# Moving the image products of a graph and mixture-of-experts kernel, and packing its slot one-hots in pairs

## The chip, the cores and the metric

The kernel runs on one core of a Trainium2 chip. A core has a matrix engine (TensorE, PE in the rows; PEld is its weight load), a vector engine (VectorE, DVE), a scalar engine (ScalarE, ACT), a general one (GpSimd, POOL) and a queue engine that issues most transfers (SyncE, SP). They run side by side and wait for each other by semaphores; sixteen DMA engines move data between the chip's memory and the core. The metric is the time of one execution on the device, in microseconds (us), the median of several.

## The reference

A batch of N = 1536 rows of D = 512 numbers goes through four layers, each added to its input: a graph layer with attention over the 36 regions of one image, a mixture of 8 experts of which each row takes 2, a second graph layer, and a small table of shifts. The change touches the first two.

```python
# layer 0, graph part; h is the normalized x, all nodes belong to image 0
img_proj = img_feats @ Wi + bi                      # 36 x 256
logits = (tanh((h @ Wf + bf)[:, None] + img_proj) @ Wa)[..., 0] + ba[0]
att = softmax(logits, axis=1)                       # 1536 x 36
img = att @ img_feats                               # 36 regions of 1024 numbers
h1 = h @ Wn + bn
msg = segment_sum(h1[src], dst) + img @ Wim + bim   # 49152 edges
x = x + relu(concat([msg, h1]) @ Wap + bap)
# layer 0, experts; xf is the normalized x
gate_vals, idx = top_k(xf @ router_w, 2)
gates = softmax(gate_vals)
for e in range(8):
    y = layernorm(xf + relu(xf @ w1[e] + b1[e]) @ w2[e] + b2[e]) * gamma[e] + beta[e]
    out = out + where(idx == e, gates, 0).sum(-1) * y
```

## The kernel before

The code gives each engine one stream of instructions, written out by hand, in the order in which they run; nothing reorders them. What sets the order around the change is that text and the semaphores in it. SyncE issues its transfers in the order of its text, and one queue serves them in that order. Rows are handled in 12 blocks of 128 (NB), or 3 spans of 512 (NJ).

**Stage one** (0 to about 60 us). SyncE issues x in three transfers (L403), wf, the edges, small vectors, img, wi (L412), wim (L413), wn, wap (L415), and more. VectorE takes statistics of a span, ScalarE normalizes it (L937), TensorE turns its blocks (L558, 128x128 each) and multiplies the span by wf (L590, 8 products of 512 columns, 16 records), ScalarE copies the results out of the sums (L933). Ahead of the third span's product TensorE computes the image projection wi x img (L580: 16 products of 36 columns, 32 records), and behind it the image product wim x img (L598: 32 products of 36 columns, 64 records) into bank 6. Then comes a one-column product (L604), whose result VectorE turns into a flag (L1277).

**Stage two** (about 60 to 199 us) runs two jobs side by side. ScalarE makes 72 tanh tiles (L975, one for each of 36 regions r and 2 halves m). VectorE builds 0/1 rows for the edges (L1249, for 8 chunks of edges at a time) and adds finished count windows (L1259, 96 of them). TensorE takes a step n = 2r + m for each tanh tile: the tile's logits (L619, 4 products), then 5 or 6 edge chunks (L631). Between the first two tanh tiles and the third, ScalarE waits for the image product and copies it to ctx_T. Behind the last step ScalarE copies the logits out, TensorE turns them (L672) and multiplies ctx_T by the upper half of wap (L679, img_out; it waits for bim in ctx_T's last column, L1328, copied by VectorE behind its counts), then h1 = wn x h (L688). VectorE goes on with the softmax, adds img_out (L1342) and reduces all counts (L1345).

**Routing** (about 431 to 464 us). VectorE ranks experts, gets each row's two slots, and builds one-hots of the slot's low part (L1467, lo_oh, 128 wide) and high part (L1465 and L1469, hi_oh) for all 12 blocks. TensorE multiplies them (L786, weights lo_oh), VectorE adds up the token list tok (L1485 to L1487), and GpSimd gathers the rows of each chunk of tokens with it (L508). Between the one-hots and tok stand the chunks' expert numbers (L1472 to L1476) and four copies and differences of gates (L1478, L1481, gate_r). SyncE issues w1's last part, b2 and gamma (L444 to L446). ScalarE waits for w1 and copies two experts' weights (take_w1), then the turned gates; TensorE multiplies gates by beta (L803), turns the first gathered rows (L816) and starts the experts (L829, L839). GpSimd needs gamma only in scale(0), behind the first finished expert rows.

## Time and profile before

| | us |
|---|---|
| median of three runs (807.12 to 809.04) | 808.5 |
| the profiled execution | 806.22 |
| its span in the trace | 804.3 |
| PE busy | 697.8 (87%) |
| DVE busy | 494.4 (61%) |
| ACT busy | 310.2 (39%) |
| POOL busy | 144.2 (18%) |

The span runs from the first to the last instruction in the trace; 1.9 us of the profiled execution lie outside it. Busy shares are means over stages with different limits, so the stage has to be looked at. The granted clock of TensorE is given as a share of 2.4 GHz: 1.00 or 0.50 (1.2 GHz), or a mean of the two in a stretch that holds a change.

### The profile page before, as it was taken

Reading aid. Unit: us, or ns where it says so; the run is one execution under the profiler, and the core shown is the slowest. Engines: PE = TensorE matmul, PEld = TensorE weight load, DVE = VectorE, ACT = ScalarE, POOL = GpSimd, SP = SyncE. Lnnn points to the kernel's source line nnn. Section 1 sums busy time; section 2 is a strip of 40 time slices with the busy share of each in tenths; the row PEclk is TensorE's granted clock in tenths of the full one; section 3 lists DMA queues with packets and bytes.
Section 4 is the critical chain, followed back from the end, with each engine's and each line's share of the span. In section 5 each row is a group of like instructions: output and inputs, shape, how many; then the busy total and the mean of one; then the engine's idle time right before and its main releaser. Section 6 shows DMA issues by size and latency. Waiting matters only on the chain.

```text
span 804.3 us, 11025 instructions
## 1 busy us (share of the span) xinstructions
PE 697.8 (87%) x3294; PEld 404.4 (50%) x3295; DVE 494.4 (61%) x1218; ACT 310.2 (39%) x413; POOL 144.2 (18%) x135
## 2 busy tenths in 40 slices
PE   3899888887999999999997399999990899999980
PEld 2573323332345456666665266766760444666660
DVE  4219999998890222311334658888884881476876
ACT  4529888882123112211221145555540443122310
POOL 5000000000000000000000138888865700000000
PEclk9979999999999999999998589999995899999995
DMA  8600000001200000000005933333425800000102
GB/s 313 215 0 1 2 1 1 1 1 65 95 0 27 0 1 21 21 13 27 26 27 194 401 119 111 130 121 114 131 79 185 287 26 1 1 1 1 53 1 104
DMA packets 29584, 58.67 MB, mean 73 GB/s; under 512 B 3586, under 2 KB 9602, under 8 KB 29283
## 3 DMA queue, kind: packets, MB, share of 16 engines
q1 hardware_dynamic: 23410, 40.49, 13.9%
q0 software_dynamic: 4400, 14.42, 5.9%
q10 hardware_dynamic: 1728, 3.15, 1.0%
q8 instruction: 29, 0.48, 0.2%
q14 instruction: 17, 0.13, 0.1%
HBM read 43.63 MB, written 14.42 MB: 72 GB/s over the span
## 4 chain that ended last, share of the span: by engine, by line
PE 53%; DVE 22%; issue 12%; DVEq 7%; DMA 3%; ACT 3%; POOLq 0%
PE ps L725 6%; DVEq L1255 5%; PE ps L878 5%; PE ps L688 5%; PE ps L711 5%; PE ps L892 5%; PE ps L739 4%; PE ps L738 4%; DVE e_mv L1515 4%; PE ps L910 3%; PE ps L909 3%; DVE counts L1259 3%; PE ps L590 3%; DVE work L1501 3%; DVE e_stats L1503 3%
## 5 line engine op out<-in xcount | busy, mean ns | idle before, releaser
L975 ACT ACTIVATE arena<-arena,img_bias 128x1536 f32<-128x1536 f32 x72 | 111.3, 1573 | 17.3 <-PE ps L619 15.5
L508 POOL DMA_INDIRECT work<-tokens_dram,tok x24 | 24.5, 1020 | 451.0 <-DVE tok L1487 443.1
L933 ACT ACTIVATE work_r<-counts 128x1536 fp32r<-128x1536 uint16 x24 | 35.5, 1482 | 132.7 <-PE ps L739 74.9
L631 PE MATMUL ps<-arena 128*128 128x288 bf16 x384 | 65.4, 292 | 17.1 <-DVE counts L1259 16.3
L829 PEld LDWEIGHTS ps<-work,arena 128*128 128x128 f32 x496 | 59.4, 196 | 27.5 <-issue 23.0
L631 PEld LDWEIGHTS ps<-arena 128*128 128x128 bf16 x384 | 30.6, 98 | 78.3 <-DVE arena L1249 38.4
L829 PE MATMUL ps<-work,arena 128*128 128x128 f32 x496 | 64.0, 284 | 6.3 <-issue 5.5
L1428 DVE SCALAR_TENSOR_TENSOR arena<-ps,arena 128x512 f32<-128x512 f32 x12 | 8.3, 692 | 95.7 <-PE ps L739 95.7
L1249 DVE TENSOR_TENSOR arena<-arena,win 128x2304 bf16<-128x2304 int16 x48 | 64.8, 1351 | 0.0
L619 PE MATMUL ps<-arena,work 128*32 128x384 f32 x576 | 62.1, 504 | 0.3 <-DVE loose L1277 0.3
L738 PE MATMUL ps<-rows_hi,work_r 128*128 128x512 f32 x144 | 61.1, 424 | 0.0
L909 PE MATMUL ps<-rows_hi,work_r 128*128 128x512 f32 x144 | 60.5, 420 | 0.0
L839 PE MATMUL ps<-arena,work 128*128 x124 | 58.4, 594 | 0.0
L739 PE MATMUL ps<-rows_lo,work_r 128*128 128x512 f32 x144 | 56.2, 391 | 0.0
L910 PE MATMUL ps<-rows_lo,work_r 128*128 128x512 f32 x144 | 56.1, 389 | 0.0
L558 PE MATMUL ps<-ident,arena 128*128 128x128 f32 x144 | 22.7, 300 | 37.5 <-issue 23.2
L725 PE MATMUL ps<-arena 128*128 128x512 f32 x96 | 49.3, 661 | 0.0
L1259 DVE TENSOR_TENSOR counts<-counts,ps 128x288 f32 x96 | 43.4, 452 | 7.6 <-DVE counts L1259 1.5
L878 PE MATMUL ps<-arena 128*128 128x512 f32 x96 | 44.5, 609 | 0.0
L892 PE MATMUL ps<-arena 128*128 128x512 f32 x96 | 43.0, 592 | 0.0
L933 ACT ACTIVATE arena<-ps 128x512 f32<-128x512 f32 (+1 forms) x44 | 24.5, 587 | 47.8 <-PE ps L590 19.4
L558 PEld LDWEIGHTS ps<-ident,arena 128*128 128x128 f32 x144 | 18.9, 155 | 46.0 <-issue 30.6
(239 smaller groups left out, 1160.7 us busy)
## 6 DMA issues: line engine op xcount, KB each, us to landing
expert_rows_dram<-work SPq DMA_DIRECT2D x31, 256.0 KB, 2.0
arena<-in_x_dram SPq DMA_DIRECT2D x6, 1024.0 KB, 8.2
arena<-in_w_dram SPq DMA_DIRECT2D x1, 4096.0 KB, 19.8
tokens_dram<-arena ACTq DMA_DIRECT2D x12, 256.0 KB, 2.0
out_dram<-arena SPq DMA_DIRECT2D x3, 1024.0 KB, 4.3
arena<-in_wim_dram SPq DMA_DIRECT2D x1, 2048.0 KB, 14.3
arena<-in_wap_dram SPq DMA_DIRECT2D x1, 2048.0 KB
arena<-in_w_dram SPq DMA_DIRECT2D x1, 2048.0 KB, 8.2
```

The lines of the kernel that those rows point to most:

```text
L631: last = mm(ps[:, 2 + (q // GC) % 4, 0:WW], oh_lo[pair % 4][:, a, :, c], oh_win[pair % 4][:, a, :, c], start=(q % GC == 0), stop=(q % GC = ...
L725: mm(bank, hT[:, k, d * P:(d + 1) * P], wap_sb[:, DC + k, :], start=False, stop=False)
L738: mm(bank, cf[d % 2][:, b, :], rows_hi[:, b, :], start=False, stop=False)
L739: last = mm(bank, cf[d % 2][:, b, :], rows_lo[0][:, b, :], start=False, stop=(b == NB - 1))
L829: last = mm(ps[:, b, c * P:(c + 1) * P], w1_now[b][:, k * F + c * P:k * F + (c + 1) * P], xsT[:, b, k, :], start=(k == 0), stop=(k == DC - 1))
L878: last = mm(ps[:, b % 4, :], xT[:, k, b * P:(b + 1) * P], wg_sb[:, k, :], start=(k == 0), stop=(k == DC - 1))
L892: last = mm(ps[:, OWN_BANKS[b % 4], :], xT[:, k, b * P:(b + 1) * P], ws_sb[:, k, :], start=(k == 0), stop=(k == DC - 1))
L909: mm(ps[:, d % 4, :], cfb[d % 2][:, s, :], rows_hi[:, s, :], start=(s == 0), stop=False)
L910: last = mm(ps[:, d % 4, :], cfb[d % 2][:, s, :], rows_lo[1][:, s, :], start=False, stop=(s == NB - 1))
L975: nc.scalar.activation(tanh_t[u][:, m, :], node_proj[:, m, :], ACT.Tanh, bias=img_bias[:, m, bass.ds(r, 1)]).then_inc(tanh_sb, 1)
L1249: last = v.tensor_tensor(to, num_win[:, :, 0:n, :].to_broadcast([P, GC, n, 2]), pairs.unsqueeze(2).to_broadcast([P, GC, n, 2]), ALU.is_equal)
L1259: v.tensor_tensor(at_base, at_base, ps[:, 2 + u % 4, 0:WW].rearrange("p (b w) -> p b w", w=WIN), ALU.add).then_inc(win_bank_free, 1)
```

## The change

Four things are changed.

The image projection (wi) is TensorE's first work, before it turns any block; img and wi are issued behind the first third of x, ahead of the other two. The image product (wim) is cut into 16 parts of 2 products, one behind the logits of each of the steps n = 4 to 19 of stage two. wim now lies where wap is to lie, so wap is loaded when the last part is done, and ScalarE copies ctx_T behind its last tanh tile.

The bias column bim gets its own semaphore and is copied early in VectorE's text. img_out is computed ahead of the turned logits and no longer behind VectorE's counts.

The slot one-hots hold two blocks side by side: element n of block 2a and of block 2a + 1 are neighbours, and the compared values are read as pairs. TensorE reads every second element.

The gate copies stand behind the token list, and gamma is issued when the second gather has landed.

```diff
-        wim_sb = at(AH + KI * PJ, KI * D).rearrange("p (k n) -> p k n", k=KI)
+        wim_sb = at(AW + DC * (PJ + D), KI * D).rearrange("p (k n) -> p k n", k=KI)
...
+            sp.wait_ge(img_ps, 2)
+            sp.dma_start(wap_sb, wap.rearrange("(k p) n -> p k n", p=P)).then_inc(wap_in, 16)
...
             sp.dma_start(b2_row, b2.partition_broadcast(P)).then_inc(b2_in, 16)
+            sp.wait_ge(xs_in[1], 16)
             sp.dma_start(gamma_row, ffn_gamma.partition_broadcast(P)).then_inc(gamma_in, 16)
...
+            pe.wait_ge(wi_in, 32)
+            for m in range(PC):
+                for k in range(KI):
+                    last = mm(ps[:, 0, m * R:(m + 1) * R], wi_sb[:, k, m * P:(m + 1) * P], img_sb[:, k, :],
+                              start=(k == 0), stop=(k == KI - 1))
+            last.then_inc(img_ps, 1)
+
             pe.wait_ge(consts_ready, 9)
...
-                    last = mm(ps[:, 3, 0:2 * SW], lo_oh[:, k, b, :], hi_oh[:, k, b, :],
+                    last = mm(ps[:, 3, 0:2 * SW], lo_oh[:, k, b // 2, :, b % 2], hi_oh[:, k, b // 2, :, b % 2],
                               start=(k == 0 and b == 0), stop=(k == TOPK - 1 and b == NB - 1))
...
-            act.wait_ge(img_ps, 2)
-            evac(ctx_T[:, :, 0:R], ps[:, 6, 0:DC * R].rearrange("p (m r) -> p m r", m=DC)).then_inc(img_ctx_ready, 1)
             tanh_region(1, 1, None)
...
+            act.wait_ge(img_ps, 2)
+            evac(ctx_T[:, :, 0:R], ps[:, 6, 0:DC * R].rearrange("p (m r) -> p m r", m=DC)).then_inc(img_ctx_ready, 1)
             act.wait_ge(att_ps, PC * R)
...
+                near, far = hi[:, :, 0:SW, :], hi[:, :, SW:2 * SW, :]
+                v.tensor_tensor(near, iota_b[:, 0:SW, :].unsqueeze(1).to_broadcast([P, NB // 2, SW, 2]),
+                                of_hi.to_broadcast([P, NB // 2, SW, 2]), ALU.is_equal)
+                link(v.tensor_tensor(lo, iota_b.unsqueeze(1).to_broadcast([P, NB // 2, P, 2]),
+                                     of_lo.to_broadcast([P, NB // 2, P, 2]), ALU.is_equal))
+                link(v.tensor_tensor(far, near, of_b.to_broadcast([P, NB // 2, SW, 2]), ALU.mult))
+                v.tensor_scalar(near, near, iota_p[:, 0:1], None, ALU.mult).then_inc(slot_oh, 1)
```

TensorE's text from the third span's product to the first step of stage two, before (L580 is the image projection, L590 the third span, L598 the image product, L619 the first logits):

```order
L576 MATMUL ps<-work 128x96 [waits tr_sb,edges_f]
L580 MATMUL ps<-img_sb,arena 128x36 [waits img_in]
L580 MATMUL ps<-img_sb,arena 128x36 x15
L590 MATMUL ps<-arena 128x512 [waits proj_sb,tr_sb,attw_in]
L590 MATMUL ps<-arena 128x512 x3
L590 MATMUL ps<-arena 128x512 [waits proj_sb]
L590 MATMUL ps<-arena 128x512 x3
L598 MATMUL ps<-img_sb,arena 128x36 [waits wim_in]
L598 MATMUL ps<-img_sb,arena 128x36 x31
L604 MATMUL ps<-outside_bf,ones_bf 128x1 [waits outside_ready]
L619 MATMUL ps<-arena,work 32x384 [waits wa_spread,tanh_sb,proj_sb,loose_ready]
```

The same place of the changed kernel (L601 is the span product, L607 the one-column product, L622 the logits):

```order
L593 MATMUL ps<-work 128x96 [waits tr_sb,edges_f]
L601 MATMUL ps<-arena 128x512 [waits proj_sb,tr_sb,attw_in]
L601 MATMUL ps<-arena 128x512 x3
L601 MATMUL ps<-arena 128x512 [waits proj_sb]
L601 MATMUL ps<-arena 128x512 x3
L607 MATMUL ps<-outside_bf,ones_bf 128x1 [waits outside_ready]
L622 MATMUL ps<-arena,work 32x384 [waits wim_in,wa_spread,tanh_sb,proj_sb,loose_ready]
```

All 48 products of 36 columns have left this place. The 16 of the projection stand at the head of TensorE's text, ahead of the first turned block (L568):

```order
L582 MATMUL ps<-img_sb,arena 128x36 [waits wi_in]
L582 MATMUL ps<-img_sb,arena 128x36 x15
L568 MATMUL ps<-ident,arena 128x128 [waits xn_ready,consts_ready]
L568 MATMUL ps<-ident,arena 128x128 x3
L568 MATMUL ps<-ident,arena 128x128 [waits xn_ready]
```

TensorE at the end of stage two, before (L672 turns the logits, L679 is img_out, L688 is h1):

```order
L654 UNCONDITIONAL_BRANCH [waits pass_out]
L672 MATMUL ps<-ident,arena 128x128 [waits logits_sb]
L672 MATMUL ps<-ident,arena 128x128 x5
L679 MATMUL ps<-arena,work 37x512 [waits img_ctx_ready,gnnw_in]
L679 MATMUL ps<-arena,work 37x512 x3
L688 MATMUL ps<-arena 128x512 [waits win_bank_free]
```

and of the changed kernel (L686 is img_out, L691 turns the logits, L703 is h1):

```order
L668 UNCONDITIONAL_BRANCH [waits pass_out]
L686 MATMUL ps<-arena,work 37x512 [waits img_ctx_ready,wap_in]
L686 MATMUL ps<-arena,work 37x512 x3
L691 MATMUL ps<-ident,arena 128x128 [waits logits_sb]
L691 MATMUL ps<-ident,arena 128x128 x5
L703 MATMUL ps<-arena 128x512 [waits win_bank_free,gnnw_in]
```

img_out has moved ahead of the turned logits. The last place is VectorE's text from the chunks' expert numbers to the token list, before:

```order
L1476 TENSOR_SCALAR chunk_e<-chunk_ef 128x32 [waits dve_order]
L1478 CAST work_r<-gate_w 128x12x8 x2
L1481 TENSOR_TENSOR work_r<-gate_w,work_r 128x12x8 [waits dve_order]
L1481 TENSOR_TENSOR work_r<-gate_w,work_r 128x12x8
L1485 TENSOR_SCALAR tok_f<-ps 128x32 [waits slot_ps]
L1486 TENSOR_TENSOR tok_f<-tok_f,ps 128x32 [waits dve_order]
L1487 CAST tok<-tok_f 128x32 [waits dve_order]
```

and of the changed kernel:

```order
L1493 TENSOR_SCALAR chunk_e<-chunk_ef 128x32 [waits dve_order]
L1495 TENSOR_SCALAR tok_f<-ps 128x32 [waits slot_ps]
L1496 TENSOR_TENSOR tok_f<-tok_f,ps 128x32 [waits dve_order]
L1497 CAST tok<-tok_f 128x32 [waits dve_order]
L1499 CAST work_r<-gate_w 128x12x8 x2
L1502 TENSOR_TENSOR work_r<-gate_w,work_r 128x12x8 [waits dve_order]
L1502 TENSOR_TENSOR work_r<-gate_w,work_r 128x12x8
```

The four gate operations have moved behind the three of the token list.

## Rows read from the trace of the kernel before

**Rows 1.** Chain that ended last, in time: start us, us, what.
```profile
38.27 4.64 PE ps L580 x32
42.91 9.14 PE ps L590 x16
52.05 8.48 PE ps L598 x64
...
200.15 5.29 PE ps L679 x8
205.44 41.41 PE ps L688 x96
...
455.33 8.64 DMA work<-tokens_dram,tok
```

**Rows 2.** Timeline, start: start us, us, engine, line, shapes, count [idle before <-releaser].
```profile
12.26 1.57 PEld L558 LDWEIGHTS ps<-ident,arena 128*128 128x128 f32 x8 [11.91 <-POOL iota_pi L497]
...
17.17 7.11 PE L590 MATMUL ps<-arena 128*128 128x512 f32 x16 [0.78 <-ACT arena L933]
...
24.11 0.80 PEld L558 LDWEIGHTS ps<-ident,arena 128*128 128x128 f32 x7 [0.29 <-issue]
```

**Rows 3.** Stretches: length, busy (records) per engine, clock granted, DMA share, GB/s.
```profile
0.00:10.00 10.00, 0.00 (x0) 0.01 (x1) 3.23 (x12) 1.50 (x3) 9.34 (x12) 1.00 0.76 267
39.00:40.00 1.00, 1.00 (x11) 1.00 (x10) 0.96 (x3) 0.00 (x0) 0.00 (x0) 1.00 0.00 0
42.00:43.00 1.00, 1.00 (x6) 1.00 (x6) 0.00 (x0) 0.00 (x0) 0.00 (x0) 0.50 0.00 0
80.00:100.00 20.00, 16.96 (x139) 6.10 (x137) 19.08 (x29) 17.20 (x12) 0.00 (x0) 1.00 0.01 2
```

**Rows 4.** Timeline, end of stage one and start of stage two.
```profile
52.09 0.60 ACT L933 ACTIVATE arena<-ps 128x512 f32<-128x512 f32 x1 [2.84 <-PE ps L590]
...
54.06 3.04 ACT L975 ACTIVATE arena<-arena,img_bias 128x1536 f32<-128x1536 f32 x2
...
60.74 0.69 DVE L1249 TENSOR_TENSOR arena<-arena,lo 128x1024 bf16<-128x1024 int16 x1
```

**Rows 5.** Timeline inside stage two.
```profile
61.35 1.35 DVE L1249 TENSOR_TENSOR arena<-arena,win 128x2304 bf16<-128x2304 int16 x1
...
66.36 1.03 DVE L1259 TENSOR_TENSOR counts<-counts,ps 128x288 f32 x2
...
67.33 0.85 PE L619 MATMUL ps<-arena,work 128*32 128x384 f32 x8
...
68.85 0.85 PE L619 MATMUL ps<-arena,work 128*32 128x384 f32 x8
...
198.07 0.45 DVE L1259 TENSOR_TENSOR counts<-counts,ps 128x288 f32 x1 [0.36 <-DVE counts L1259]
```

**Rows 6.** Timeline behind stage two.
```profile
196.92 0.87 PE L672 MATMUL ps<-ident,arena 128*128 128x128 f32 x6
...
206.08 31.77 DVE L1345 TENSOR_REDUCE arena<-counts 128x1536 f32<-128x18432 uint16 x1
```

**Rows 7.** Timeline, slot one-hots and token list.
```profile
449.90 1.75 DVE L1467 TENSOR_TENSOR work<-lo 128x1536 bf16<-128x1536 bf16 x1
...
451.68 0.56 DVE L1469 TENSOR_TENSOR work<-work,lo 128x384 bf16<-128x384 bf16 x1
...
452.65 0.82 PE L786 MATMUL ps<-work 128*128 128x64 bf16 x12 [2.26 <-DVE work L1471]
...
454.43 0.18 DVE L1485 TENSOR_SCALAR tok_f<-ps 128x32 f32<-128x32 f32 x1
```

**Rows 8.** Timeline, weights taken and first gathered rows turned.
```profile
456.48 2.00 ACT L933 ACTIVATE arena<-arena 128x1024 f32 x2 [15.54 <-DMA arena<-in_w_dram]
...
464.10 1.09 PE L816 MATMUL ps<-ident,work 128*128 128x128 f32 x4 [0.46 <-DMA work<-tokens_dram,tok]
```

**Rows 9.** Groups of the page: busy us, mean ns of one | idle before, releaser.
```profile
L631 PEld LDWEIGHTS ps<-arena 128*128 128x128 bf16 x384 | 30.6, 98 | 78.3 <-DVE arena L1249 38.4
```

86 lines of the change are left out of this document (42 added, 44 removed).

## The prediction

> **What bounds the kernel now.** I read the chain of waits in order of time first, since only what stands on it can give time back. The change touches it in three places: the products of 36 columns in stage one, the products at the end of stage two, and the gathers behind the token list [rows 1]. Then I read the timeline around each place, and stretches of it for busy time and clock. In stage two itself VectorE is the limit: 19.08 us busy of 20, TensorE 16.96, ScalarE 17.20, the clock at its upper level [rows 3]. So TensorE has room there and none in stage one. Ahead of stage two nothing of it can start: VectorE's first edge rows begin at 60.74 [rows 4], 8.69 us behind the end of the third span's product at 52.05 [rows 1], though they need only that product's results and the flag computed behind the image product.
>
> Times below are those of the profiled execution, 806.22 us; the median of the runs is 2.3 us above it, and I add that at the end.
>
> **Projection in front: plus 2.9 us at the head.** TensorE's first block starts at 12.26, when the last constant is there, and the first span's product at 17.17, 4.91 us later [rows 2]. Now 32 records of 36 columns stand in front. They need 2.25 MB (a third of x, img, wi); in the first 10 us the queue moved 2.67 MB [rows 3], so I take 10 us for their landing, 9.5 to 11 with the spread between sixteen engines. One record costs 0.091 us at 2.4 GHz (11 in a microsecond) and about 0.163 at 1.2 (6 in a microsecond) [rows 3]. The start is slow whatever the clock column says: eight weight loads of the first blocks take 1.57 us, seven later ones 0.80 [rows 2]. So 32 x 0.163 = 5.2 us, to 15.2, and with the old 4.91 us the first span's product starts at 20.1, 2.9 later. The ends: 9.5 + 2.9 + 4.9 = 17.3, plus 0.2; 11 + 5.2 + 4.9 = 21.1, plus 4. The later thirds of x and wf come 1.2 MB, some 3 us, later, by which time TensorE is as late itself; they should hide.
>
> **Projection and image product out of stage one: minus 6.7 and minus 7.9.** The 32 records' 4.64 us go. With them goes the lower clock that they left: it is 1.00 at 39 us and 0.50 at 42 [rows 3], and the third span's product takes 9.14 us against 7.11 for the first [rows 1, 2]. That is 2.0 more. Its end moves from 52.05 to 52.05 + 2.9 - 6.7 = 48.3. From there ScalarE copies 0.60 us [rows 4], and VectorE's first edge rows follow about 0.15 later: 0.75 in place of 8.69, so VectorE starts at about 49.0.
>
> **The start of stage two: plus 1.6.** What was hidden by the image product is now late on TensorE. The first tanh tile starts 2.0 us behind the third product (54.06 less 52.05) and takes half of 3.04 [rows 4], so the first logits start 3.5 us behind it, 2.8 behind VectorE's start; before they started together with it. VectorE adds its first windows 5.6 us behind its start (66.36 less 60.74) [rows 4, 5]. A step at 2.4 GHz takes TensorE 1.52 us (67.33 to 68.85 [rows 5], 1.57 with a sixth chunk now and then). But a pause of 3.5 us can bring the lower level: img_out ran at 0.66 us a record (5.29 for 8), where 0.44 is usual (7.11 for 16), behind a pause of 2.35 us (197.80 to 200.15) [rows 1, 2, 6]. Two steps at 1.2 GHz are 6 us rather than 3. The first window is then just in time, at 2.8 + 1.5 + 1.1 = 5.4; the second is needed at 6.2 and done at about 7.8. So VectorE waits 1.6 once. The ends: 0 if the clock stays up, 3 if it rises late.
>
> **The sixteen parts in stage two: plus 0.3.** Each adds 4 records, 4 x 0.091 = 0.37 us, to a step: 1.57 + 0.37 = 1.94. VectorE needs (198.52 less 60.74) / 72 = 1.91 a step [rows 4, 5]. TensorE gets a lead of 0.3 a step in the steps before the first part and loses 0.03 in each of the sixteen. The ends: 0, and, if a part costs 0.6 by switching between kinds of operands, 16 x 0.26 less a lead of 1.2, which is 3.0. I take 0.3, near the price that the row of unbroken products gives.
>
> **The end of stage two: minus 4.1.** Before, h1 began at 205.44 [rows 1], 8.6 us behind the last chunk, which the turned logits follow at 196.92 [rows 6]. Now img_out follows that chunk at once: 8 x 0.44 = 3.6, then the turned logits, 0.87 [rows 6], 4.5 in all. ScalarE's copy of ctx_T stands ahead of its logits, where it had nothing to do. VectorE's last window is added by 198.52, before h1 wants the banks. VectorE's softmax starts 1.3 us later than it did, but img_out is there by then, and the 31.77 us reduce [rows 6] moves up from 206.08 to about 204; against h1, which moves up 4.1, it loses 2. It ended 9 us before h1's 41.41 did [rows 1], so that hides. The ends: minus 4.4 and minus 2. wap now loads in the middle of the stage, more than 100 us before its use; the later copy of bim, too, is early.
>
> **Routing: plus 0.2.** The one-hot of 1536 takes 1.75 us. The paired 16-bit comparisons of stage two take 0.69 for 1024 and 1.35 for 2304 [rows 4, 5, 7]: a line through both gives 0.95 for 1536 and 0.36 for 384 instead of 0.56. So a half saves 0.8 + 0.2 + 0.2, both 2.4 us. The gates behind tok take another 0.7 off, since slot products were done at 453.47 and tok began at 454.43 [rows 7]; reading every second weight can take it back: stage two's loads of that kind average 98 ns [rows 9], those here, 12 in 0.82 us, at most 68 [rows 7]. The first gather then issues 2.3 to 3.1 us earlier than 455.33 [rows 1]. Does that move the end? TensorE waited for it 0.46 us only [rows 8]: what was nearly as late is the chain from w1 (ScalarE until 456.48 [rows 8]), through the two weight copies, the gates and beta. That chain is not shortened. Worse, the gathers now compete with w1's last megabytes: of 0.5 MB that can go in before 456.48, at 400 GB/s, w1 may lose 1.3 us. Gamma, late by some 12 us, is needed only when the first expert's rows are finished, and its products start behind the rows turned at 464.10 [rows 8]. Sum: minus 0.45 plus a half of 1.3, plus 0.2; ends minus 0.5 and plus 1.
>
> **Sum:** 2.9 - 6.7 - 7.9 + 1.6 + 0.3 - 4.1 + 0.2 = -13.7. 806.22 - 13.7 = 792.5 for the profiled execution, 808.5 - 13.7 = 794.8 for the median. The stages behind are taken as they are.
>
> **The rivals.**
> - *TensorE becomes the limit of stage two.* For it: 1.94 against 1.91 us a step is no margin. Against it: only 16 of 72 steps. With 0.6 us a part and a late clock it costs 3.0 + 1.4 more: 799.
> - *The clock falls while the parts run, and stays.* For it: twice, products of 36 columns brought it to 0.50 [rows 3], and here it would be step n = 4. Then a step is 2 x 1.57 + 4 x 0.163 = 3.8 us against VectorE's 1.91, and 16 parts cost 30 less the lead: 822, slower than before. It outweighs all gains from about 8 slow parts on. Against it: here they are a fifth of TensorE's time, among products of 384 and 288 columns, under which the clock stayed at 1.00.
> - *The projection wakes the engine.* Blocks of the first span then turn at the later price, 0.8 us less for each eight records or so, and only ScalarE's copies count: 1.6 us earlier, 793.2. Against it: elsewhere such products lowered the clock. The Trainium skill (TensorE: Matmul & The Clock Gate, What's actually happening) says that the engine idles at 1.2 GHz by default and goes to 2.4 after sustained busy time, not asking how wide the products are. By that rule this rival would be the forecast; the slow first loads above agree with its first half, the fall behind the projection, at 42 us, speaks against the second.
> - *Routing gains what it is shortened by.* If w1 lands as early and beta's products are not the next limit, 2 us more come: 792.5. Against it: the 0.46 us of the wait.
> - *The parts cancel:* the later thirds of x hold the head back by 8 us and more, and stage two pays 5. Within 0.3% of before; nothing in the rows points to it.
>
> **How the numbers follow.** Forecast 0.58, TensorE limits stage two 0.16, projection wakes the engine 0.10, routing gains 0.09, the clock stays low 0.05, cancelled 0.02. The predicted time is the first's, 794.8. For 8 in 10 the range takes in the cases at 792.5, 793.2 and 799 and most of the ends of head and end (each 2 us or so): 790.5 to 799.5. A change of 0.3%, 2.4 us, is about what a measurement can tell here: faster 0.92, within 0.02, slower 0.06 (of the cases that end beyond, the slow clock and a rest).
>
> **What would show it.** In the trace after: the projection from 10 to 15 us and the first span's product near 20; the third at 7.1 us in place of 9.1, ending near 48; edge rows at 49; first logits near 52; stage two of 140 us, with VectorE waiting a microsecond or two for TensorE in its first ten; last window near 189; img_out at 0.44 a record and h1 4.5 us behind the last chunk; one-hots of 0.95 us; w1 taken no earlier against the last residual than before. I am wrong if wi lands after 12, if the clock is 0.50 within steps 4 to 19, or if VectorE's steps in stage two are longer than 1.95 us.

## The result and the profile after

The changed kernel takes 800.9 us (median of 5 runs, 799.05 to 802.6) against 808.5 us before (5 runs, 806.3 to 809.25). The ratio is 0.990, interval 0.988 to 0.993. It is faster, as forecast, but by about half of the forecast, and 800.9 lies outside the range of 790.5 to 799.5. The profiled execution took 800.92 us with a span of 799.0; that of before, 806.22, stood at the fast end of its scatter, so the two profiles are only 5.3 us apart.

First the chain that ended last of the changed kernel (start us, us, what), which answers to [rows 1].

```profile
10.43 7.04 PE ps L582 x32
...
21.86 7.12 PE ps L601 x16
...
42.96 6.88 PE ps L601 x16
...
62.27 0.78 PE ps L622 x8
63.05 0.56 PE ps L642 x4
63.62 0.64 PE ps L634 x5
64.25 0.78 PE ps L622 x8
...
190.38 3.55 PE ps L686 x8
...
194.74 41.22 PE ps L703 x96
...
239.95 1.07 PE ps L568 x4
241.02 42.36 PE ps L726 x96
```

The projection (L582) is at the head and takes 7.04 us. The third span's product takes 6.88 us where it took 9.14, and nothing follows it before stage two. At the end, img_out (L686) takes 3.55 us for 5.29, and h1 (L703) starts at 194.74 for 205.44: 10.7 us earlier. The forecast for this point was 13.9. In a second profile of each kernel (before_again and after_again, below) the distance is 11.4, 206.20 and 194.78.

The timeline around the start and the end of stage two (start us, us, engine, line, shapes, count, idle before and what ended it), to be held against [rows 4 to 6]:

```profile
50.63 0.69 DVE L1264 TENSOR_TENSOR arena<-arena,lo 128x1024 bf16<-128x1024 int16 x1
...
53.56 1.51 PE L622 MATMUL ps<-arena,work 128*32 128x384 f32 x8 [3.73 <-ACT arena L990]
...
58.88 0.46 DVE L1274 TENSOR_TENSOR counts<-counts,ps 128x288 f32 x1 [2.06 <-PE ps L634]
...
191.66 0.46 DVE L1274 TENSOR_TENSOR counts<-counts,ps 128x288 f32 x1 [0.36 <-DVE counts L1274]
...
197.49 31.80 DVE L1360 TENSOR_REDUCE arena<-counts 128x1536 f32<-128x18432 uint16 x1
```

VectorE starts its edge rows 10.1 us earlier than before (50.63 for 60.74), the first logits come 2.9 us behind it and at 1.51 us for 8 records rather than 0.85, so the clock is low there (the first eight before took 1.51 us too, but nothing waited for them), and VectorE waits 2.06 us for its second window. Its last window is added 6.4 us earlier than before (191.66 + 0.46 for 198.07 + 0.45): stage two became 3.7 us longer, 141.5 for 137.8.

The routing, to be held against [rows 7, 8]:

```profile
439.57 0.95 DVE L1485 TENSOR_TENSOR work<-lo 128x1536 bf16<-128x1536 bf16 x1
440.56 0.36 DVE L1487 TENSOR_TENSOR work<-work,lo 128x384 bf16<-128x384 bf16 x1
441.32 0.82 PE L801 MATMUL ps<-work 128*128 128x64 bf16 x12 [1.06 <-DVE work L1488]
442.40 0.18 DVE L1495 TENSOR_SCALAR tok_f<-ps 128x32 f32<-128x32 f32 x1
...
446.80 2.00 ACT L948 ACTIVATE arena<-arena 128x1024 f32 x2 [14.78 <-DMA arena<-in_w_dram]
...
453.90 1.12 PE L831 MATMUL ps<-ident,work 128*128 128x128 f32 x4
```

The one-hots take 0.95 and 0.36 us, the two figures of the forecast, and TensorE no longer waits for the gather before L831. Then comes what the forecast had not thought of. These are the first expert's products before (L829 the first half of the feed-forward, x16 for each 128 tokens; L1501 VectorE's first addition of finished rows):

```profile
465.97 3.75 PE L829 MATMUL ps<-work,arena 128*128 128x128 f32 x16 [0.78 <-ACT work L933]
...
472.25 2.05 PE L829 MATMUL ps<-work,arena 128*128 128x128 f32 x16
...
477.30 0.69 DVE L1501 TENSOR_TENSOR work<-ps,work 128x512 f32<-128x512 f32 x1 [1.26 <-PE ps L839]
```

and after (L844 and L1518):

```profile
455.79 3.75 PE L844 MATMUL ps<-work,arena 128*128 128x128 f32 x16 [0.78 <-ACT work L948]
...
462.82 3.78 PE L844 MATMUL ps<-work,arena 128*128 128x128 f32 x16
...
472.17 0.69 DVE L1518 TENSOR_TENSOR work<-ps,work 128x512 f32<-128x512 f32 x1 [3.52 <-PE ps L854]
```

Before, the second 16 records take 2.05 us; after, again 3.78. From the first products to the first added rows it is 11.3 us before and 16.4 after. The granted clock says the same for the stretch behind the first 16 records (stretch, length, busy and records of PE, PEld, DVE, ACT, POOL, granted clock, DMA share, GB/s), first before, then after:

```profile
472.00:477.00 5.00, 5.00 (x27) 3.41 (x28) 2.36 (x4) 3.04 (x5) 0.57 (x1) 1.00 0.20 57
```

```profile
464.00:471.00 7.00, 7.00 (x22) 4.72 (x21) 1.28 (x2) 2.71 (x5) 0.00 (x0) 0.50 0.08 29
```

In both the first 16 records take 3.75 us, with the clock low: it had fallen while TensorE waited in the routing (at 436 before, at 424 after). Before, it is back 4.5 us behind the start of these products (470.5), after only 16 us behind it (471.9). So the account of the two profiles is: h1 10.7 us earlier; 1.4 given back up to the routing; 0.9 won in it (first products 10.2 earlier); then 5.1 lost to the clock; end 5.3 earlier.

### The profile page after: what moved, and what is told of

The parts are those of the page before. It is cut to its first block, busy times and chain, and to the rows that moved or that the text cites. A ratio compares the mean times of both kernels' runs of the same rounds, so it can differ in the third digit from the quotient of the medians.

```text
span 799.0 us, 11026 instructions
## 1 busy us (share of the span) xinstructions
PE 702.0 (88%) x3294; PEld 409.4 (51%) x3295; DVE 492.1 (62%) x1218; ACT 310.5 (39%) x413; POOL 144.7 (18%) x135
## 4 chain that ended last, share of the span: by engine, by line
PE 60%; DVE 19%; issue 9%; DVEq 5%; DMA 3%; ACT 3%; ACTq 0%; SPq 0%
PE ps L740 6%; PE ps L893 5%; PE ps L726 5%; PE ps L703 5%; PE ps L907 5%; PE ps L754 4%; PE ps L753 4%; DVEq L1270 4%; DVE e_mv L1532 4%; PE ps L925 3%; PE ps L924 3%; PE ps L601 3%; DVE work L1518 3%; DVE e_stats L1520 2%; PE ps L622 2%
## 5 line engine op out<-in xcount | busy, mean ns | idle before, releaser
L990 ACT ACTIVATE arena<-arena,img_bias 128x1536 f32<-128x1536 f32 x72 | 111.4, 1574 | 16.7 <-PE ps L622 15.8
L844 PEld LDWEIGHTS ps<-work,arena 128*128 128x128 f32 x496 | 61.2, 201 | 28.4 <-issue 24.0
L844 PE MATMUL ps<-work,arena 128*128 128x128 f32 x496 | 65.8, 288 | 6.3 <-issue 5.4
L622 PE MATMUL ps<-arena,work 128*32 128x384 f32 x576 | 62.7, 508 | 3.7 <-ACT arena L990 3.7
L634 PEld LDWEIGHTS ps<-arena 128*128 128x128 bf16 x384 | 32.6, 102 | 60.4 <-DVE arena L1264 26.9
L854 PE MATMUL ps<-arena,work 128*128 x124 | 60.0, 608 | 0.0
L1274 DVE TENSOR_TENSOR counts<-counts,ps 128x288 f32 x96 | 43.4, 452 | 11.3 <-PE ps L634 4.6
L740 PE MATMUL ps<-arena 128*128 128x512 f32 x96 | 49.1, 659 | 0.0
L893 PE MATMUL ps<-arena 128*128 128x512 f32 x96 | 44.5, 609 | 0.0
L568 PE MATMUL ps<-ident,arena 128*128 128x128 f32 x144 | 23.0, 303 | 24.1 <-issue 23.1
L907 PE MATMUL ps<-arena 128*128 128x512 f32 x96 | 43.0, 592 | 0.0
L726 PE MATMUL ps<-arena 128*128 128x512 f32 x96 | 42.6, 606 | 0.0
L948 ACT ACTIVATE arena<-ps 128x512 f32<-128x512 f32 (+1 forms) x44 | 24.6, 587 | 44.2 <-PE ps L568 22.3
## 6 DMA issues: line engine op xcount, KB each, us to landing
arena<-in_wim_dram SPq DMA_DIRECT2D x1, 2048.0 KB, 10.9
```

The lines of the kernel that those rows point to most:

```text
L622: last = mm(ps[t * CW:(t + 1) * CW, h, 0:NQ], wa_col[:, m, CW - 1 - k:2 * CW - 1 - k], tanh_t[r % 3][:, m, t * NQ:(t + 1) * NQ], start=(k ...
L634: last = mm(ps[:, 2 + (q // GC) % 4, 0:WW], oh_lo[pair % 4][:, a, :, c], oh_win[pair % 4][:, a, :, c], start=(q % GC == 0), stop=(q % GC = ...
L726: last = mm(ps[:, 2 + b % 4, :], hT[:, k, b * P:(b + 1) * P], wap_sb[:, k, :], start=(k == 0), stop=(k == DC - 1))
L740: mm(bank, hT[:, k, d * P:(d + 1) * P], wap_sb[:, DC + k, :], start=False, stop=False)
L844: last = mm(ps[:, b, c * P:(c + 1) * P], w1_now[b][:, k * F + c * P:k * F + (c + 1) * P], xsT[:, b, k, :], start=(k == 0), stop=(k == DC - 1))
L893: last = mm(ps[:, b % 4, :], xT[:, k, b * P:(b + 1) * P], wg_sb[:, k, :], start=(k == 0), stop=(k == DC - 1))
```

## The experiments

In all of them "distance" is the time from the first expert's first products to VectorE's first added rows. All kernels compute the whole result. Fillers and delaying copies add work whose result nobody reads.

### The same two kernels again, and the routing part alone

Is the late clock an accident of one execution, and does it come from the routing part? The routing part undone, on the changed kernel (route_back), and the routing part alone, on the kernel before (route_only, the same edit the other way round):

```diff
-            sp.wait_ge(xs_in[1], 16)
...
-        lo_oh = work[:, 2560:2560 + NB * P].bitcast(BF16).rearrange("p (k a n c) -> p k a n c", k=TOPK, a=NB // 2, c=2)
+        lo_oh = work[:, 2560:2560 + NB * P].bitcast(BF16).rearrange("p (k b n) -> p k b n", k=TOPK, b=NB)
...
-                    last = mm(ps[:, 3, 0:2 * SW], lo_oh[:, k, b // 2, :, b % 2], hi_oh[:, k, b // 2, :, b % 2],
+                    last = mm(ps[:, 3, 0:2 * SW], lo_oh[:, k, b, :], hi_oh[:, k, b, :],
```

**after_again.** 

> The changed kernel, unaltered, profiled a second time. In its first profile TensorE's clock went back to 1.00 at 472 us, 16 us behind the first expert's products (455.8); in the kernel before 4 us behind them (470.2 against 466.0), and 5.1 us of the gain were lost in that place. Theory A (chance: where the rise falls changes from execution to execution of one and the same program): this profile shows another delay, by a microsecond or more, and the executions of one kernel scatter by 3 us. Theory B (the new timing of gathers, gamma or gates brings it about): the delay is 16 us again, within 1 us. Stage one and two are the same in both: first span's product at 21.9, third ends at 49.8, h1 at 194.7.

**before_again.** 

> The kernel before, unaltered, profiled a second time. Theory A (chance): the clock's rise behind the first expert's products comes at another delay than 4.2 us. Theory B (the change brings the late rise about): 4.2 us again, within 1 us.

**route_back.** 

> The changed kernel with the routing part undone: one-hots of one block a row, gates ahead of the token list, gamma issued right behind b2; stages one and two stay changed. Prediction's step: routing costs 0.2 (minus 0.5 to plus 1), so the time is that of the changed kernel within 1 us. Theory B (routing brings the late rise): the clock rises about 4 us behind the first expert's products, as in the kernel before, and the time is 4 to 5 us below the changed kernel, 796. Theory A: the delay is anything, and time within 1 us of it on the mean.

**route_only.** 

> The kernel before with the routing part alone: paired one-hots, gates behind the token list, late gamma. Stages one and two as before. Prediction's step: 808.7, plus 0.2. Theory B: the clock rises late and the time is 4 to 5 us above the kernel before, 813. Token list 2.9 us earlier against the one-hots' start than before; weights taken at the same distance from the last residual (25.7 us), since w1's landing sets that, not the token list.

| | us (lowest to highest, runs) | ratio to before |
|---|---|---|
| after_again | 799.8 (796.85 to 805.41, 10) | 0.990 [0.987, 0.993] |
| before_again | 807.3 (1 run) | |
| route_back | 799.8 (793.54 to 801.26, 4) | 0.989 [0.983, 0.994] |
| route_only | 810.4 (805.71 to 811.53, 10) | 1.003 [1.000, 1.006] |

Before and before_again rise early (distance 11.3 in both), after and after_again late (16.4 and 16.2). The routing part alone is worth nothing, or costs up to 2: it is not the half microsecond of gain and the half of loss that the forecast weighed. Route_only and before_again run the same instructions up to the routing, and their gates' input (sel_bf) is written at 442.04 and 442.03. The first products come at 466.00 in route_only, 1.0 us earlier than the 467.04 of before_again, but then:

```profile
472.00:476.00 4.00, 4.00 (x16) 3.35 (x17) 1.28 (x2) 1.64 (x2) 0.96 (x1) 0.50 0.22 68
...
482.11 0.69 DVE L1504 TENSOR_TENSOR work<-ps,work 128x512 f32<-128x512 f32 x1 [3.26 <-PE ps L840]
```

Started one microsecond earlier, the products have 16.1 us of distance, and the clock rises at 481.6 instead of 471.4. Route_back tells that the late rise doesn't need the routing part: with it undone the list of tokens is 3.1 us later, the first products stand at 455.13, and the distance is still 15.9. What the routing part does gain is visible: from sel_bf to the written token list it is 10.7 us in every kernel with it and 13.8 without; from the first copy of w1 to the first products it is 9.0 and 9.6. And w1 is not held back by the earlier gathers: from sel_bf to ScalarE's first copy of it 14.5 and 15.1 us with the routing part (the two profiles of after), 15.0 without it (route_back).

### Head, parts and fillers

Three kernels each take one of the suspected terms, one takes away the pauses of TensorE before the experts. All start from the changed kernel.

proj_spread puts the projection between the turned blocks (2 and 4 products behind the second and fourth block of a span, in the last span 2 and 2):

```diff
-                turn_rows(TR_X, xn, 0, j * JB, (j + 1) * JB)
+                turn_rows(TR_X, xn, 0, j * JB, j * JB + 2)
+                proj_part(2)
+                turn_rows(TR_X, xn, 0, j * JB + 2, (j + 1) * JB)
+                proj_part(4 if j < 2 else 2)
```

ctx_thin computes one product of the image product in each of the steps 4 to 35 rather than two in 4 to 19:

```diff
-                    if 4 <= n < 4 + DC * KI // 2:
-                        context_part(n - 4)
+                    if 4 <= n < 4 + DC * KI:
+                        context_one(n - 4)
```

ctx_gap puts 16 of the 32 products into TensorE's pause ahead of stage two, and one in each of the steps 4 to 19:

```diff
+            pe.wait_ge(wim_in, 16)
+            for i in range(16):
+                context_one(i)
             pe.wait_ge(loose_ready, 1)
...
-                    if 4 <= n < 4 + DC * KI // 2:
-                        context_part(n - 4)
+                    if 4 <= n < 4 + DC * KI - 16:
+                        context_one(n - 4 + 16)
```

kept_busy puts 150 filler products of 128 columns into the places where TensorE waits in the routing (20, 60, 8, 14, 40, and 8 right ahead of the first expert's products):

```diff
+            def fill(n):
+                for _ in range(n):
+                    mm(ps[:, 0, 0:P], ones_bf[:], before_bf[:], start=True, stop=True)
+
+            fill(20)
             pe.wait_ge(sel_ready, 1)
...
             turn_tokens(0, 0, 0, None)
+            fill(8)
             hidden(0, 0, None)
```

**proj_spread.** 

> The changed kernel with the image projection cut up: 2 products behind the second block of each span and 4, 4 and 2 behind the fourth, in place of 16 at the head. Theory (the head's 4.7 us come from 32 cold records of 0.22 us and nothing else): the first span's product starts at 18 in place of 21.3 to 21.9, the third one ends 2 to 3 us earlier than in the changed kernel (47 instead of 49.8), and the time is 2 to 3 us lower. Rival (the later thirds of x and wf hold the head): the first span's product starts at 20 or later.

**ctx_thin.** 

> The changed kernel with the image product in 32 single products, one behind the logits of each of the steps 4 to 35, in place of 16 pairs. Theory (with a pair TensorE needs 2.03 us a step and VectorE 1.91, so 1.9 us are lost in the 16 steps; with one, 1.53 + 0.05 + 0.23 = 1.8): VectorE sets all steps, stage two from the first edge rows to the last window takes 139.6 in place of 141.5, and the start's wait of 2 us is all that is left over the kernel before (137.8). Rival (the wait at the start costs all of the 3.7, the pairs cost nothing): 141.5 again.

**ctx_gap.** 

> The changed kernel with 16 of the 32 image products in TensorE's pause ahead of stage two (from 49.8 to 53.6) and 16 single ones in the steps 4 to 19. Theory: they fit into the pause (32 records of 0.091 are 2.9 us), keep TensorE from pausing, and the steps have room for one each; the low clock at the start of stage two (52 to 59 us) comes a little later or as before, and stage two takes 138 to 139.6 in place of 141.5. Rival (products of 36 columns lower the clock like a pause): the clock is as low as before and the wait of 2 us at the start stays: 139.6.

**kept_busy.** 

> The changed kernel with 150 products of 128 bf16 columns, whose result nobody reads, in TensorE's waits between the last router product and the first expert (20 ahead of the expert choice, 60 and 8 ahead of the two slot products, 14 and 40 ahead of the turned gates, 8 ahead of the first expert). Theory: from 424 to 472 us the clock is low because TensorE mostly waits, and whether it rises with the first expert's products or only 16 us behind them hangs on where these fall. Then with the waits filled it is at 1.00 before the first expert, the first expert's products take 2.0 us and not 3.75, the first expert rows are added 10 us behind them and not 16.3, and the time is 5 to 9 us below the changed kernel: 792 to 795. Rival: the distance to the first expert rows is set by gathers, copies and the clock only follows; then it stays at 16 us and the time gains 2 us at most.

| | us (lowest to highest, runs) | ratio to before | stage two | distance |
|---|---|---|---|---|
| proj_spread | 797.8 (796.53 to 800.56, 4) | 0.988 [0.982, 0.994] | 140.6 | 16.1 |
| ctx_thin | 796.3 (792.76 to 797.54, 5) | 0.986 [0.980, 0.992] | 138.8 | 11.3 |
| ctx_gap | 798.5 (797.22 to 798.87, 4) | 0.987 [0.982, 0.993] | 137.8 | 16.1 |
| kept_busy | 795.0 (790.23 to 795.79, 4) | 0.982 [0.975, 0.989] | 141.5 | 10.0 |

The head. In proj_spread TensorE turns its first blocks at 12.28, as before, and the span's product starts 3.3 us earlier than after:

```profile
16.28 1.19 PEld L587 LDWEIGHTS ps<-img_sb,arena 128*128 128x128 f32 x8
...
18.56 1.98 PE L610 MATMUL ps<-arena 128*128 128x512 f32 x4 [0.97 <-DMA ba_sb<-in_ba_dram]
```

Eight records of the projection load in 1.19 us there, 0.15 each, 0.22 in the changed kernel. That is no price of its own: in the trace they start 0.21 us apart up to 16.7 us, where the clock rises, and 0.11 apart behind it. And the last thing that the product waits for is now ba, a small vector behind wf, the edges and wa in the queue: the later landing of what stands behind x, which the forecast let hide, is the next limit at once, and hides only as long as the projection is in front.

The parts. In ctx_thin a step with one product and five chunks takes 1.76 us (69.82 to 71.58), below VectorE's 1.91:

```profile
69.82 0.85 PE L622 MATMUL ps<-arena,work 128*32 128x384 f32 x8
70.60 0.41 PE L641 MATMUL ps<-img_sb,arena 128*128 128x36 f32 x2
...
71.58 0.85 PE L622 MATMUL ps<-arena,work 128*32 128x384 f32 x8
```

Stage two is 2.7 us shorter than in the profile of after for the same products, and 1.8 shorter than in after_again (140.6): the unchanged text differs by itself, mostly in VectorE's wait at the start, 2.06 us in one and 1.44 in the other. So proj_spread's 140.6, too, is no gain. In ctx_gap stage two is as short as before, 137.8. The clock stays up through the 16 products in the pause, and the first logits take 0.85 us there, not 1.51:

```profile
51.46 3.74 PE L610 MATMUL ps<-img_sb,arena 128*128 128x36 f32 x32
55.33 0.85 PE L632 MATMUL ps<-arena,work 128*32 128x384 f32 x8
```

VectorE, too, adds its first windows without a wait. One profile doesn't show that the 16 products did this, though. Late_4 (below) has the text of the changed kernel in this place, with the pause, and the clock stayed up there as well; its stage two is 139.1:

```profile
52.97 0.85 PE L622 MATMUL ps<-arena,work 128*32 128x384 f32 x8 [3.72 <-ACT arena L990]
```

Ctx_gap is not faster in the end than ctx_thin. In its traced execution VectorE starts stage two late, at 52.39, since its third span's product ended late; the head differs by up to 2.5 us between executions of one kernel (60.74 in before and 63.28 in before_again for the same row). And at the experts it has the late rise. Ctx_thin and proj_spread have the same text from stage three on. Here are their stretches 458 to 462, ctx_thin first:

```profile
458.00:462.00 4.00, 3.93 (x25) 2.89 (x25) 2.29 (x5) 2.20 (x4) 0.96 (x1) 1.00 0.23 72
...
463.86 0.69 DVE L1517 TENSOR_TENSOR work<-ps,work 128x512 f32<-128x512 f32 x1 [1.26 <-PE ps L853]
```

```profile
458.00:462.00 4.00, 4.00 (x17) 3.35 (x17) 1.28 (x2) 1.41 (x2) 0.95 (x1) 0.50 0.22 68
...
467.83 0.69 DVE L1527 TENSOR_TENSOR work<-ps,work 128x512 f32<-128x512 f32 x1 [3.22 <-PE ps L863]
```

Proj_spread starts its expert 0.8 us earlier (451.77, ctx_thin 452.53) and has its first rows 4.0 us later. With the same instructions this cannot lie in the text of either. The direct test is kept_busy: the fillers lie in waits, the first products come no earlier than after (456.76), and yet the second 16 records take 2.05 us:

```profile
456.76 2.75 PE L855 MATMUL ps<-work,arena 128*128 128x128 f32 x16
...
461.74 2.05 PE L855 MATMUL ps<-work,arena 128*128 128x128 f32 x16
...
466.80 0.69 DVE L1530 TENSOR_TENSOR work<-ps,work 128x512 f32<-128x512 f32 x1 [1.26 <-PE ps L865]
```

Its median is 4.8 to 5.9 us below those of after_again and after; in its profile the distance is 6.3 us shorter and the first products 1.0 later than after, 5.4 on balance. So the late clock costs the changed kernel about 5 us, shown by taking it away. That this is also what it loses against the kernel before rests on the profiles: the kernel before was not run with fillers, and might gain by them too. (The fillers don't keep the clock up throughout: it fell and rose three times between 424 and 458.)

### Delaying the first products on purpose

If one microsecond earlier brings a late rise, some delay should bring an early one. These kernels put copies on ScalarE between the landing of w1 and its use: 5 and 9 copies of 56 numbers (late_1, late_2), 12 of 40 (late_3), 18 of 28 (late_4), and on route_only 7 of 40 (route_late) and 14 of 36 (route_late2):

```diff
             act.wait_ge(w1_in, 48)
+            for i in range(18):
+                evac(ps[:, 0, i * 28:(i + 1) * 28], ident[:, 0:28])
             for j in range(2):
                 take_w1(j, j, None)
```

**late_1.** 

> The changed kernel with five ScalarE copies of 128x56 (about 0.2 us each, some 1 us in all) between w1's landing and the first weight copy; nobody reads them. They delay all of the start of the experts by 1 us and change nothing else. Theory (where the first expert's products fall against the course of the clock decides whether it rises with them): the distance from the first expert's products to the first added rows jumps between 16.2 and 11.3 us for one of the two delays, and there the kernel is 3 to 4 us faster than the changed kernel although it was made to wait. Rival (the change made the start of the experts slower in another way): 16.2 in both, and 1 us slower than the changed kernel.

**late_2.** 

> The same with nine copies, some 2 us. Theory: as for five copies; at least one of the two shows 11.3 us and a time of 796 to 797. Rival: 16.2 us and 802 to 803.

**late_3.** 

> The changed kernel with twelve such copies (some 1.6 us). Five and nine of them left the distance at 16.2 us. Theory: the kernels with the early rise started 2.3 to 2.5 us behind the place at which the clock could change, the changed kernel 1.0 to 1.4; 1.6 us more come to 2.6 to 3.0, so the distance is 11.3 us or less and the time 797 to 798. Rival: 16.2 us, and 802.

**late_4.** 

> The changed kernel with eighteen copies of 128x28 (some 2.4 us, 1.5 after the part that hides). Theory: 11.3 us or less in place of 16.2, the profile 2 to 4 us shorter than the changed kernel's. Rival: 16.2 us, and 1.5 us longer.

**route_late.** 

> The kernel before with the routing part alone, and seven ScalarE copies of 128x40 (some 1.0 us) ahead of the first weight copy, which nobody reads. Up to there it is the kernel before: the clock falls at 437.2. The kernel before starts the first expert's products at 467.0 and the clock rises at 471.4; with the routing part alone they start 1.04 us earlier, 466.0, and it rises at 481.6. Theory (where they fall against the course of the clock decides): held back by that 1 us, they start at 467.0 again, the clock rises at 471.4, the first rows are added 11.3 us behind and not 16.1, and the kernel is 3.8 us faster than with the routing part alone, 806.6 against 810.4, for having been made to wait. Rival (packed one-hots, late gamma or early gathers make the start slow): 16.1 us, and 1 us slower than the routing part alone, 811.4.

**route_late2.** 

> As the seven copies on the kernel before with the routing part, but with fourteen of 128x36 (some 1.9 us). The seven moved the first expert's products by 0.1 to 0.2 us only: they ran while the weight copy's address was being read, which takes ScalarE some 0.9 us. So 1.9 us should move them by about 1.0, from 24.0 to 25.0 us behind the expert choice, where the kernel before has them (24.7 and 25.0, with the early rise). Theory (place against the course of the clock): distance to the first added rows 11.3 us, the profile 3 to 4 us shorter than with the routing part alone. Rival: 16 us and 1 us longer.

| | us (lowest to highest, runs) | ratio to before | sel_bf to products | distance |
|---|---|---|---|---|
| late_1 | 801.6 (798.89 to 805.71, 10) | 0.992 [0.989, 0.995] | 23.8 | 16.2 |
| late_2 | 801.5 (797.03 to 805.16, 10) | 0.992 [0.989, 0.996] | 24.0 | 16.2 |
| late_3 | 800.6 (797.5 to 802.24, 5) | 0.992 [0.988, 0.995] | 24.2 | 16.1 |
| late_4 | 796.5 (793.63 to 799.57, 4) | 0.986 [0.981, 0.991] | 25.1 | 10.9 |
| route_late | 810.5 (800.55 to 811.72, 10) | 1.002 [0.999, 1.005] | 24.1 | 15.9 |
| route_late2 | 808.2 (806.17 to 811.59, 10) | 1.000 [0.997, 1.003] | 24.6 | 11.0 |

The first four that I tried of these (late_1 to late_3 and route_late) missed their aim. The copies ran, as this row of late_1 shows, but the products moved hardly at all (23.8 to 24.2 us behind sel_bf; 23.5 and 24.1 in the two profiles of after): ScalarE had idle time between the landing of w1 and its first copy (0.95 us in after), and the delaying ones went into it: the first copy of w1 comes 1.1 us behind the landing in late_1 and 1.6 in late_3. In late_3's expectation, the place at which the clock could change is an inference from the moments at which it had changed in earlier traces. The run missed its aim and doesn't test it.

```profile
447.13 0.77 ACT L948 ACTIVATE ps<-ident 128x56 f32<-128x56 f32 x5 [14.15 <-DMA arena<-in_w_dram]
```

The two with more copies did move them (w1's first copy 2.2 and 1.8 us behind its landing), by 1.0 to 1.6 us in late_4 and 0.6 in route_late2 against route_only, and in both the clock was back for the second 16 records. The rows of late_4:

```profile
454.01 3.61 PE L844 MATMUL ps<-work,arena 128*128 128x128 f32 x16 [0.78 <-ACT work L948]
...
459.84 2.05 PE L844 MATMUL ps<-work,arena 128*128 128x128 f32 x16
```

Late_4 makes TensorE wait longer for the same data and its median is 3.3 to 4.4 us below those of after_again and after (its traced execution, 793.6, also came out of stage two 3 us early, which is no work of the copies); route_late2 is some 2 us below route_only, with intervals that overlap. Neither is proof by its time alone, since single executions of one kernel scatter by up to 11 us here, late_4's four by 5.9. Their profiles, with the others, are: early rise in before, before_again, ctx_thin, late_4, route_late2 and in the kernels with fillers; late rise in after, after_again, route_back, route_only, proj_spread, ctx_gap and the four failed delays.

### Put together

spread_thin is proj_spread with ctx_thin. all_three adds fillers in the places of kept_busy, 85 instead of 40 at the fifth.

```diff
+                if j == 2:
+                    fill(85)
```

**spread_thin.** 

> The changed kernel with the projection cut up over the spans and the image product in single parts over steps 4 to 35, both as tried alone. If the two terms are separate (3.3 us at the head, 2.7 in stage two), h1 begins 6 us earlier than in the changed kernel, at 188.6; if the head's gain is given back in stage two (it was 140.6 there with the projection cut up, so no sign of it), at 191. The median is 794 to 795 with a late clock at the experts, 790 to 791 with an early one.

**all_three.** 

> The same with TensorE's waits ahead of the experts filled with products that nobody reads, with 85 in place of 40 in the longest one, since there the filled waits ran out and the clock fell again at 451 us. Theory: the clock is at 1.00 from the slot products to behind the first expert, the distance from its products to the first added rows is 9 to 10 us, and the median is 786 to 789, the fastest of all. Rival (the products in the waits hold w1's transfer or the gates back): weights taken 1 to 2 us later and 788 to 791.

Spread_thin took 793.6 us (789.52 to 799.79, 4 runs), ratio 0.985 [0.978, 0.991]. Its h1 begins at 189.3, so the two terms are separate, within a microsecond. Its four executions stand in two groups, 789.5 and 790.0, 797.2 and 799.8, with a mean granted clock of 0.939 and 0.942 against 0.934 and 0.928; the profile, of the one at 790.0, has a distance of 10.6. That the longer pair had the late rise was not seen, since they have no trace. All_three took 788.8 us, ratio 0.977 [0.973, 0.981], and its six executions lie within 1.4 us (788.49 to 789.88); next to it come the four of ctx_gap, within 1.7, then the five of before, within 3, the others 3.6 to 11. It beats both kernels, by 19.7 and 12.1 us. But its profile (789.9) is no shorter than that of spread_thin (790.0): what its fillers seem to remove is the longer executions. Its expectation held for the median only. The clock fell again at 450.3, just ahead of the products, the distance is 10.6 and not 9 to 10, and ScalarE takes w1 later, as the rival had it (16.4 us behind sel_bf, 14.7 in spread_thin). Its chain of experts starts thus (L863 the products, L1538 the first added rows):

```profile
450.89 3.35 PE L863 MATMUL ps<-work,arena 128*128 128x128 f32 x16 [0.18 <-ACT work L968]
...
456.46 2.05 PE L863 MATMUL ps<-work,arena 128*128 128x128 f32 x16
...
461.52 0.69 DVE L1538 TENSOR_TENSOR work<-ps,work 128x512 f32<-128x512 f32 x1 [1.26 <-PE ps L873]
```

## Why the prediction failed

It missed by 6.1 us on the median. In the profiles 3.2 us are lost before h1, 1.4 between h1 and the routing and 5.1 at the experts, and the last two stand in no term of the sum; the routing gave back 1.1 and the end 0.2. That makes 8.4 us between the forecast of 13.7 and the 5.3 of the two profiles. On the medians it is 6.1, since the profile of before was 2.3 us below its median and that of after is at it.

**Head: plus 2.9 forecast, 4.7 measured.** The term that failed is "32 x 0.163 = 5.2 us", and in it the price of a record. wi was nearly in time (10.43 against the 10 taken), but the records took 7.04 us in all. The forecast's two prices, 0.091 and 0.163, are counts: 11 and 6 records in a microsecond [rows 3]. A stretch counts every record that touches it, and one of the six is the third span's. From start to start the distance is larger, and it could be read from the trace of before (the last row has the shortest, the median and the longest duration of a record in ns):

```profile
38.80 1.40 PE L580 MATMUL ps<-img_sb,arena 128*128 128x36 f32 x11
...
41.65 1.26 PE L580 MATMUL ps<-img_sb,arena 128*128 128x36 f32 x5
...
L580 PE MATMUL ps<-img_sb,arena x32: 215/279/409, 38.1 to 42.5; 128*128 128x36 f32 x32
```

Records overlap, so the last one's own length comes off: 1.40 - 0.28 is 10 distances of 0.112 us at the upper level, 1.26 - 0.41 is 4 of 0.213 at the lower. At the head the records start 0.213 apart as well, so they had the plain price of the lower level, and 32 x 0.213 = 6.8 would have been the term. The upper end, 21.1 for the first span product, was too low as well (21.86). The rival that the projection wakes the engine did not come:

```profile
17.06 1.76 PEld L568 LDWEIGHTS ps<-ident,arena 128*128 128x128 f32 x8
```

Eight loads behind 7 us of projection take 1.76 us, not 0.80. The trace's own list of the granted clock begins at 21.36 us in after, with 1.00; before that a stretch reads 1.00 only because the list has no entry. In the ten traces with the projection in front the list begins 9.4 to 16.1 us behind the first product, in the eight that turn blocks first 3.9 to 8.6. Where it begins inside the first span's product, this takes longer: 8.76 us in after_again and 9.43 in late_2, 7.12 in after. No term of the sum had that. By the Trainium skill (TensorE: Matmul & The Clock Gate, What's actually happening) the engine starts at 1.2 GHz and sustained work releases it. The first half fits the records 0.213 us apart; the second leaves open why the rise came so much later behind the projection.

**Stage one: minus 14.6 forecast, right.** The 4.64 us are gone, the third span's product is at 6.88 (forecast 7.1), the gap of 8.7 us to VectorE's first edge rows is gone: it ended at 49.84, they started at 50.63, 0.79 later for 0.75.

**Start of stage two: plus 1.6 forecast, right in place and mechanism.** First logits 2.9 us behind VectorE (2.8 forecast), at the low clock, and one wait of 2.06 us for the second window. Whether the clock is down there is not settled by the text: late_4 has the same text, and neither the low clock nor the wait. So ctx_gap, which keeps TensorE at work there and has neither, doesn't settle it.

**Sixteen parts: plus 0.3 forecast, about 2 measured.** The failed step is "each adds 4 x 0.091 = 0.37", the same misread price; 4 x 0.112 is 0.45. A step of five chunks takes 1.98 in the chain above (62.27 to 64.25), where it is 1.52 without a part: 0.46. Sixteen steps took 32.4 us (62.27 to 94.68), 2.03 each against the 1.91 of VectorE, so TensorE was the limit through all of them, 16 x 0.12 = 1.9 us. VectorE's waits in them add up to 2.1 us, and to 1.6 in late_4. I had named this rival and given it 0.16; its price of "0.6 a part" was too high and its mechanism the true one. Single products stay below VectorE's step: in ctx_thin they add 0.24 for two records, VectorE waits for none of those steps, and the stage is 138.8.

**End of stage two: minus 4.1 forecast, minus 4.3 measured.** From the last added window to h1 it is 2.6 us where it was 6.9. In the second profiles it is 2.5 where it was 5.1, since img_out took 3.60 us in before_again and not the 5.29 of [rows 1]: 1.7 us of this gain hang on a low clock in one profile of before. The reduce moved from 206.08 to 197.49, more than the forecast's 2, and hid as before.

**Between: 1.4 not in the sum.** Most of it is a low clock at the start of the next product: 42.36 us in the chain for L726's 96 records, against 41.20 in the profile of before, and 1.07 for four turned blocks ahead of it.

**Routing: plus 0.2 forecast, minus 0.9 at the first products, plus 4 at the first added rows.** The one-hots, the token list (3.1 us earlier, forecast 2.3 to 3.1), the absent cost of strided weight reads (12 loads in 0.66 us, as before) and the late gamma went as forecast or better; the feared theft of bandwidth from w1 did not happen. On strided reads the Trainium skill (TensorE: Matmul & The Clock Gate, Weight-path perf modes — Fast Weight Load (FWL) and DoubleRow) says that the fast load takes packed or strided weights, and the trace agrees in that the strided loads took no longer. But "The stages behind are taken as they are" was the sentence that failed, with the larger part of the miss in the profiles. Before, the rise of the clock at the experts' start came 4.5 us behind their first products and after it came at 16 us. The row that showed the risk was in the trace of before: the 3.75 us of the first 16 records there, against 2.05 of the next.

**What stays open.** Shown is that the same text from stage three on can rise early or late (ctx_thin and proj_spread), that 0.6 to 1.6 us of delay goes with the change from late to early in two pairs, and that work in TensorE's pauses takes the loss away (kept_busy, all_three), in all_three with most of the scatter. Not shown is which moment decides. Neither the time from the fall of the clock (28.6 to 32.2 us late, 29.6 to 31.3 early) nor that from sel_bf (23.5 to 24.7 late, 23.7 to 25.1 early) divides the two groups. Chance as the reason why one profile is early and another late is not ruled out either.

I also can't say how often each kernel goes either way, since only one or two executions of each have a trace. But the mean granted clock of every execution is known, and it speaks against a kernel before that always rises early. Of its 19 executions beside after_again, seven took 805.8 to 807.6 us at 0.932 to 0.935, and seven 810.1 to 812.8 at 0.925 to 0.931. From 0.935 to 0.926 is some 15 us more at the lower level (an estimate: twice the missing share times the span). In the traces without fillers the stretch at 0.50 that ends at the experts is 34 us long with an early rise and 44 to 48 with a late one, so a late rise would be of that size. So the 5.1 us separate the two profiles and are what fillers give back to the changed kernel. How much of the 6.1 on the medians they make is not shown.

## What to carry to other kernels

Where a stage starts with the clock down, what an edit ahead of it saves is not passed on one to one: look in the trace at when the clock comes back there, treat that moment as a term of its own with two values (here 5 us apart), and put idle products into the waits before it rather than shift the start. Cut moved work to the size that leaves the engine below its neighbour's step (one product in 32 steps, not two in 16). Price small products by the distance from start to start, not by counting them in a stretch, and at both levels of the clock: a record that looked like 0.091 and 0.163 us was 0.112 and 0.213. And take a second profile of the kernel before: the same rows there moved by 1.7 us (img_out) and 2.5 us (the head).

## What the runs showed of the hardware

- The granted clock of a stretch at the program's start reads 1.00 (0 to 10 us in [rows 3]) because the trace has no entry there yet. The first entry stands at 16.48 us in before and 21.36 in after, and up to it the durations are those of the lower level: 0.213 us from one record of 36 columns to the next, 0.22 for a weight load that later takes 0.11.
- Records of 36 columns (f32, weights of 128x128) start 0.112 us apart at the upper level, in an unbroken row and between products of another kind alike (there with some 0.02 for the first of a group), and 0.213 at the lower, in an unbroken row and as the first work of the program alike.
- The clock came up 9.4 to 16.1 us behind TensorE's first product where the projection stood in front, 3.9 to 8.6 where turned blocks did.
- The rise of the clock under the same kind of work at the experts' start came either 1.5 to 4.5 or 15 to 16 us behind the first products, and nothing between, in 18 traces.
